# Moving one weight load to the casting DMA queue and interleaving two projections, in a fused attention and FFN kernel on eight cores

### What is the reference?

```python
# x: (8, 2048, 1024) float32
def attn(x):
    q = x @ w_q.T + b_q              # 129 columns
    k = x @ w_k.T + b_k              # 129 columns
    v = x @ w_v.T + b_v              # 1024 columns
    k_full = concat([k_0, k], axis=1)    # one extra "sink" row ahead
    v_full = concat([v_0, v], axis=1)
    attn = softmax(q @ k_full.T)
    return x + attn @ v_full
def ffn(h):
    lil = up_aux @ (lora_up @ (lora_down @ down_aux))
    return h @ W.T + b + h @ lil.T
x = layernorm(x + attn(x))
x = layernorm(x + ffn(x))
```

### What was edited?

The eight loads of the V weights move from SyncE's queue to GpSimd's, behind those of `XT`, and cast on the way, straight into `wvb`. The float32 copy in `X1f` and VectorE's cast go away, and with them one step of VectorE's count; the V projection waits for the loads themselves (semaphore `dg3`). The K matmuls move into the chunk loop: as each chunk of `XT` arrives, four matmuls for Q and four for K follow. The two drains that signal Q done and K done now stand together behind the loop. What ScalarE waits for and does is as before.

```diff
-V_WVCAST = 3
-V_VE0 = 3
-V_SSINK = 20
...
+V_VE0 = 2
+V_SSINK = 19
...
@@ gpsimd
                     g.dma_start(XT[:, c * S:(c + 1) * S],
                                 xT_d[c * 128:(c + 1) * 128, :]).then_inc(dgc[c], 16)
+                for c in range(ND):
+                    g.dma_start(wvb[:, c * D:(c + 1) * D],
+                                wvT_d[c * 128:(c + 1) * 128, :]).then_inc(dg3, 16)
                 g.dma_start(k0mb[:, :], k0m_d[:, :]).then_inc(dg, 16)
@@ sync
-                for c in range(ND):
-                    sy.dma_start(X1f[:, 8192 + c * 1024: 8192 + (c + 1) * 1024],
-                                 wvT_d[c * 128:(c + 1) * 128, :]).then_inc(dwv, 16)
@@ tensor
                                   wqkb[:, c * 258: c * 258 + 128],
                                   XT[:, c * S + n0: c * S + n1],
                                   start=(c == 0), stop=(c == ND - 1))
-                te.drain(fusable=True).then_inc(t, 1)
-                for n in range(NC4):
-                    n0, n1 = n * 512, (n + 1) * 512
-                    outp = (pv[n // 2])[:, (n % 2) * 512:(n % 2 + 1) * 512]
-                    for c in range(ND):
+                    for n in range(NC4):
+                        n0, n1 = n * 512, (n + 1) * 512
+                        outp = (pv[n // 2])[:, (n % 2) * 512:(n % 2 + 1) * 512]
                         te.matmul(outp,
                                   wqkb[:, c * 258 + 128: c * 258 + 256],
                                   XT[:, c * S + n0: c * S + n1],
                                   start=(c == 0), stop=(c == ND - 1))
+                te.drain(fusable=True).then_inc(t, 1)
                 te.drain(fusable=True).then_inc(t, 1)
@@ tensor, V projection
-                                te.wait_ge(v, V_WVCAST)
+                                te.wait_ge(dg3, 128)
@@ vector
-                ve.wait_ge(dwv, 128)
-                ve.tensor_copy(wvb, X1f[:, 8192:16384]).then_inc(v, 1)
                 ve.wait_ge(dsy, DSY_PRO)
```

More of the change, by code:

```diff
@@ L32 @@
 V_VHONES = 2
-V_WVCAST = 3
-V_VE0 = 3
-V_SSINK = 20
-V_M0 = 20
-V_PACK = 37
-V_PACKT = 38
+V_VE0 = 2
+V_SSINK = 19
+V_M0 = 19
+V_PACK = 36
+V_PACKT = 37
 SC_QM, SC_KM, SC_E2, SC_PSINK = 1, 2, 3, 4
@@ L189, in build_nc @@
         dlp = es.enter_context(nc.semaphore("dlp"))
-        dwv = es.enter_context(nc.semaphore("dwv"))
+        dg3 = es.enter_context(nc.semaphore("dg3"))
         AR = sb("AR", [128, 32768], BF16)
```

### What does the profiler show before the change?

The page is one execution under the profiler, slowest core; times in us unless marked ns, Lnnn a source line. Parts: engine busy times, 40 slices in busy tenths (PEclk is TensorE's granted clock), DMA queues, the critical chain, the costliest instruction groups (busy, mean ns, idle before and its releaser), DMA issues.

```text
span 470.9 us, 5163 instructions; the slowest of 8 cores (462.1 to 470.9 us)
## 1 busy us (share of the span) xinstructions
PE 383.3 (81%) x1893; PEld 167.2 (36%) x1893; DVE 199.6 (42%) x323; ACT 103.0 (22%) x120; POOL 13.5 (3%) x29
## 2 busy tenths in 40 slices
PE   0333999999998858888999999999977888899993
PEld 0000333333443323333444444444444454434331
DVE  6003003333339980000645545354554332667765
ACT  0000230000000006882211121111222233333333
POOL 8000000000000000001000000000000000000000
PEclk9999999999979998999999999999995559999997
DMA  7999000000000003006121211212121420233233
GB/s 152 242 236 170 9 2 0 0 1 0 1 0 1 1 0 90 1 0 115 45 90 47 84 51 54 81 47 88 47 66 67 136 89 0 90 135 130 96 134 134
DMA packets 10728, 32.16 MB, mean 68 GB/s; under 512 B 1744, under 2 KB 2896, under 8 KB 10704
## 3 DMA queue, kind: packets, MB, share of 16 engines
q1 hardware_dynamic: 7552, 25.77, 16.4%
q0 software_dynamic: 3152, 6.06, 8.2%
HBM read 28.95 MB, written 8.39 MB: 79 GB/s over the span
## 4 chain that ended last, share of the span: by engine, by line
issue 39%; PEld 29%; PEldq 9%; DMA 9%; DVE 8%; POOL 2%; DVEq 2%; ACT 1%; ACTq 0%; SPq 0%; POOLq 0%
DMA AR<-xT 9%; PEld pv L402 5%; PEld pq L403 5%; PEld pv L319 5%; PEld pq L460 4%; PEld pv L443 3%; DVE mcols L534 3%; DVE modd L537 2%; PEldq L430 2%; PEldq L469 1%; DVE modd L538 1%; PEld pq L404 1%; PEldq L381 1%; PEldq L405 1%; POOL AR L222 1%
## 5 line engine op out<-in xcount | busy, mean ns | idle before, releaser
L404 PE MATMUL pq<-Vh,AR 128*128 128x512 bf16 x256 | 97.2, 380 | 0.0
L403 PE MATMUL pq<-Vh,AR 128*128 128x512 bf16 x256 | 96.4, 377 | 0.0
L460 PE MATMUL pq<-Vh,AR 128*128 128x512 bf16 x256 | 60.4, 379 | 5.6 <-issue 5.2
L319 PE MATMUL pv<-AR 128*128 128x512 bf16 x256 | 57.8, 379 | 3.9 <-issue 3.9
L527 DVE TENSOR_TENSOR Vh<-pv,X1f 128x1024 bf16<-128x1024 f32 x16 | 19.6, 1226 | 66.8 <-PEq L323 66.8
L402 PE MATMUL pv<-Vh,AR 128*128 128x1 bf16 x256 | 42.1, 164 | 7.1 <-DVEq L559 4.5
L286 PE MATMUL pq<-AR 128*128 128x512 bf16 x32 | 14.9, 622 | 36.6 <-DMA AR<-xT 36.6
L402 PEld LDWEIGHTS pv<-Vh,AR 128*128 128x128 bf16 x256 | 25.0, 98 | 43.2 <-issue 14.5
L460 PEld LDWEIGHTS pq<-Vh,AR 128*128 128x128 bf16 x256 | 23.8, 97 | 39.0 <-issue 12.8
L319 PEld LDWEIGHTS pv<-AR 128*128 128x128 bf16 x256 | 23.9, 97 | 37.8 <-issue 11.3
L403 PEld LDWEIGHTS pq<-Vh,AR 128*128 128x128 bf16 x256 | 24.5, 96 | 29.0
(11 more groups left out here) (114 smaller groups left out, 429.0 us busy)
## 6 DMA issues: line engine op xcount, KB each, us to landing
xs<-x SPq DMA_DIRECT2D x16, 512.0 KB, 3.8
out<-o1s SPq DMA_DIRECT2D x15, 512.0 KB, 2.6
AR<-xT POOLq DMA_DIRECT2D x8, 512.0 KB, 30.5
X1f<-wvT SPq DMA_DIRECT2D x8, 512.0 KB, 21.5
xs<-WT SPq DMA_DIRECT2D x8, 512.0 KB, 3.6
AR<-wqkT POOLq DMA_DIRECT2D x8, 64.5 KB, 27.1
X1f<-bvb SPq DMA_DIRECT2D x1, 512.0 KB, 4.0
QmT<-lpack POOLq DMA_DIRECT2D x1, 512.0 KB, 6.0
```

What stands on the lines that cost most here:

```text
L319: ins = te.matmul(pv[tt % 2][:, n0:n1], XT[:, c * S + tt * 128: c * S + (tt + 1) * 128], wvb[:, c * D + n0: c * D + n1], start=(c == 0), s ...
L403: te.matmul(PO[j % 2][:, 0:512], lhs, r1_, start=first, stop=last)
L404: te.matmul(PO[j % 2][:, 512:1024], lhs, r2_, start=first, stop=last)
L460: te.matmul(FO[j % 2][:, n0:n1], X1T[:, c * S + j * 128: c * S + (j + 1) * 128], WeffT[:, c * D + n0: c * D + n1], start=(c == 0), stop=False)
```

### How long did it take before?

| | |
|---|---|
| device time, two runs | 473.38 and 478.74 us |
| the profiled execution: device time | 472.48 us |
| its span on the slowest core (core 2) | 470.9 us |
| spans of the eight cores | 462.1 to 470.9 us |
| mean granted TensorE clock of the cores | 0.947 to 0.978 |
| TensorE busy on core 2 | 383.3 us (81%) |
| VectorE busy | 199.6 us (42%) |
| ScalarE busy | 103.0 us (22%) |

### What was predicted before the run?

The XT load by the DMA engines was taken to bound the kernel until the V projection. Last chunk at 33 plus 14.8 us puts V near 48, 19 us earlier: 476 - 19 = 457 us, between 450 and 465.

### Faster or slower?

Run time went down by 3.4%.

The changed kernel takes 457.55 us (median of 11 runs, 455.32 to 460.04) against 473.70 us for the kernel before (10 runs, 471.89 to 478.74). The ratio is 0.9659 with a 95% interval of 0.9629 to 0.9688: 3.4% faster, about 16 us. The profiled execution took 457.76 us; the spans of its cores are 451.0 to 455.9 us (before 462.1 to 470.9), their mean granted clocks 0.939 to 0.959 (before 0.947 to 0.978).

The account below looks back on a forecast made before the run.

Parts of the forecast that it names:

- The input would be loaded in full DMA engines: Loading stage: until the V projection starts, the kernel is bound by the XT load, with DMA engines 95% busy in the first 35 us.
- The time of the last chunk, 33 us: End of the input load: with V weights queued behind, the last XT chunk comes at 33 us, well before 49.7.
- 35.5 us by the mean rate of the kernel before: Late bound for the input load: XT, wqk and bias need 32 us at 13.6 MB in about 46 us.
- 27 us by the 2.8 us between its last two chunks: Early bound for the input load: it ends near 27 us at an undisturbed 2.8 us a chunk.
- The V weights would land just in time: Behind the input load: 4.2 MB of V weights need another 10 to 14 us, landing by 43 to 47; V starts just behind.
- From the last chunk to the V projection, 14.8 us: Last chunk to V start: matmuls 3.7, ScalarE wait 3.4, two rows 7.1, gaps 0.6; 14.8 us instead of 17.2.
- The eight matmuls of the last chunk: Behind the last chunk: eight Q and K matmuls at the loading stage's half rate take 3.7 us.
- The two-row matmuls: Ahead of the V projection: the two rows of Q and K take 7.1 us, as before.
- the wait for ScalarE would be 3.4 us: Behind the last chunk's matmuls: TensorE waits 3.4 us for ScalarE's table load and eviction of Q, which K used to hide.
- The gain: forecast 19 us: Whole kernel: V starts near 48 instead of 66.86, 19 us earlier; everything behind is the same work.
- some of the gain to come back as a lower clock: Whole kernel: some gain may be lost to a lower granted clock, since TensorE rests less; no size given.
- The danger that was named: Loading stage: GpSimd's queue alone can't fill the DMA engines; XT ends near 47, V starts at 62, 471 us; no separate chance.

### Why was the prediction right, and where its terms were off?

The forecast was 457 us, between 450 and 465, against 473.4 to 478.7 before; measured are 457.55 us and a ratio of 0.9659. "Medians" below are over the eight cores of one profiled execution.

**The main cause is the order of the loads.** In the kernel before, 4 MB of V weights (MB are 1024 x 1024 bytes here) came on a second queue beside the input, and the input's queue had only 60% of the DMA engines' time from 4 to 38 us; in the changed kernel it has all of it, and the last input chunk starts its matmuls at 37.5 instead of 49.4 us (medians of the cores). Two runs show that this is it. The changed kernel with only the order turned round, V weights ahead of the input in the same queue, had its last chunk at 49.3 us again and took 0.9942 of the time before, instead of 0.9659. And the loads moved without the interleaving gave 461.89 us (ratio 0.9788), with the last chunk at 37.6 us: about 10 of the 16 us.

**The input would be loaded in full DMA engines: right. The time of the last chunk, 33 us: too early.** It was set between two bounds, 35.5 us by the mean rate of the kernel before and 27 us by the 2.8 us between its last two chunks. The chunks of 1.13 MB came 3.8 us apart, 0.30 MB per us, which is the mean rate of before (13.6 MB in 46 us) and nothing faster. Even the bound of 35.5 us was 2 us early: 1.1 us of that is what the V weights queued behind cost, since with them issued only once the whole input had landed, the last chunk came at 36.4; the rest stays open. The gap of 2.8 us was no rate: with the V weights so held back, six of eight cores again showed 2.8 us between the last two chunks, while the mean spacing stayed 3.6 to 3.75. The last gap of a queue must not be read as its rate. Over all kernels its median was 2.8 to 3.0 us in the four where nothing large follows the last chunk in its queue, and 3.6 to 4.0 us in the three where the V weights follow; why, was not tried. The Trainium skill, "DMA: Bandwidth & Descriptors", section "Specifications", gives a core a limit of about 358 GB/s at the HBM, half of its stack's 716 GB/s; 1.13 MB (1.18 million bytes) in 3.8 us are 311 GB/s, below it.

**The V weights would land just in time: right.** They were put at 43 to 47 us. No core of the changed kernel waited for them, with V starts from 51.1 to 53.5 us. With ScalarE's function table loaded early (one small activation put ahead of its wait for Q), which moved the V start to 50.2 us (median), five of eight cores did, by 0.4 to 1.2 us, so there they land at 48.8 to 50.6 us. That is 1.8 to 3.6 us behind the later of the two figures, the same error as in the term ahead of it.

**From the last chunk to the V projection, 14.8 us: measured 14.6 (median of the cores' own intervals), by luck: two errors cancel.** The eight matmuls of the last chunk were taken at the rate of the loading stage before, 3.7 us; they took 1.9 on seven of eight cores. With four matmuls a chunk TensorE takes 1.87 us for four on every chunk of every core of the kernel before; with eight a chunk it ran most groups at full rate, 1.02 us for four. With the interleaving alone and the loads as before, the last eight took 1.9 us on seven of eight cores too, so it is the interleaving that does this. The two-row matmuls were taken at 7.1 us, as before; they took 8.8 (median). TensorE had just stood still for 3.6 us, and on the slowest core the granted clock around their start was 0.50. In the four kernels with a wait of 3.6 us there, 31 of 32 cores took 8.35 us or more and one 7.07; with a gap of 0.24 us, as before, all took 7.07. That the wait for ScalarE would be 3.4 us was right (3.6): with the function table loaded early it fell to 2.3 us, by the table's 1.3. The Trainium skill, "ScalarE: Activation LUTs", section "What ACT_TABLE_LOAD costs", gives about 1283 ns for that load; the trace has 1.28 us.

**The interleaving is the smaller part.** Alone it started the V projection 2.7 us earlier, and the time was 470.02 us, 0.9979 of before with an interval that holds 1. On top of the moved loads it started V 3.5 us earlier, and the ratios are 0.9659 against 0.9788, which makes 4 to 6 us, more than the V start accounts for; each was measured beside its own runs of the kernel before, and why it is more stays open. It takes 8 us of K matmuls off the end of the load and gives back 3.6 us of waiting for ScalarE, which K used to hide, and 1.7 us of clock.

**The gain: forecast 19 us, measured 16.** The V projection starts 14.8 us earlier, not 19: the last chunk was expected 16.7 us earlier and came 11.9 earlier. That the number 457 was hit to half a microsecond is luck: the gain was 3 us too large, and the kernel before, measured again, took 473.7 and not the 476.1 of its two first runs. The device time fell by 1.3 us more than the V start moved. It is that of the slowest core, and in the profiled executions the slowest core needed 404.0 us behind its V start before and 402.4 after, while the median core needed 398.9 and 400.1. The late dip of the granted clock differs between cores of one execution (before, from 360 to 380 us, 0.50 on core 2 and 0.99 or more on core 3), and the cores' spans before differ by 8.8 us, so a difference of 1.3 us is within this spread; a separate cause was not sought. The prediction allowed for some of the gain to come back as a lower clock. The cores' mean granted clocks are lower, 0.939 to 0.959 against 0.947 to 0.978, part of it by dips in the loading stage; behind its V start the median core needed 1.2 us more. No run tests whether the clock is the cause of that.

**The danger that was named, that GpSimd's queue alone couldn't fill the DMA engines, did not come.** It would have given 471 us; the queue alone filled them to 103% by the sum of its packets.

### What carries over to other kernels?

When DMA engines are full, a load that is needed later and flows beside an earlier one takes a share of them. Put it behind, in the same queue (it cost 1.1 us there instead of 12), and not behind a wait, which here left the engines idle, landed the weights too late and took 463.44 us instead of 457.55. Rate such a stage by all bytes over all its time, not by the gap between its last transfers. And when work is moved into a load to hide it, look at what it used to hide itself: here an eviction and a table load that came to stand bare, and a clock that fell while TensorE waited for them.

### What did the runs show of the hardware that was not expected?

- A short rest of TensorE has a price behind it, here of 1.5 to 3 us where it came. A wait of 3.3 us for the V weights was followed by a first tile of 6.8 us instead of 3.8; a wait of 3.6 us for ScalarE by two-row matmuls of 8.8 us (median) instead of 7.1. The length of the rest alone doesn't decide it: waits of 2.0 to 2.5 us for the V weights were followed by first tiles of about 5.5 us on three cores, and waits of 2.4 and 2.7 us by the usual 3.85 on two others. With a gap of 2.3 us ahead of the two-row matmuls, the three cores that had already run part of the last chunk's matmuls at half rate took 8.5 to 8.8 us, the five others 7.07.
- The granted clock of the windows can't be relied on in the first stage of the kernel before. It reads 1.00 from the start, while four 512-column matmuls take 1.87 us there (0.43 us from one to the next); at full rate the changed kernel's take 1.02. The length of a group of equal matmuls tells the level there, the column does not.
- Loads that wait behind others in GpSimd's queue cost those ahead of them about 1 us of 37, so 16 input and weight loads and 8 V loads could be issued at once, from 1.5 to 14.4 us, with no care for pacing.
